# Hiding later keys: from mask matmuls on the scores to a minimum on the probabilities, with a new order of all steps

## Chip, cores and metric

One Trainium2 chip, 8 cores. The time is the device time in microseconds of the slowest core. Each core has a matmul engine (TensorE, PE), VectorE (DVE), ScalarE (ACT), GpSimd (POOL) and SyncE (SP), which issues most of the DMAs.

## The reference

A block of a transformer: layer norm, causal attention with rotary embedding, residual, layer norm, a linear layer with mixture-of-experts LoRA, residual. x is (2, 1024, 512), with 32 heads of 16.

```python
q = _apply_rotary((x @ wq).reshape(b, s, H, HD), cos, sin)      # k likewise; v without rotary
scores = jnp.einsum('bqhd,bkhd->bhqk', q, k) * scale
scores = jnp.where(causal[None, None], scores, jnp.finfo(scores.dtype).min)
probs = jax.nn.softmax(scores, axis=-1)
out = jnp.einsum('bhqk,bkhd->bqhd', probs, v).reshape(b, s, d)
x = x + out @ wo
# then: logits = xf @ W_router.T, the two best of 8 experts,
# out = xf @ W_base.T + b_base + 2 * sum over both of p * (xf @ A.T) @ B.T
```

## The kernel before

Four cores share one of the two batches. Each core holds all 1024 tokens of its batch as keys, in 8 blocks of 128, and owns every fourth token as a query: 32 queries in each block, 256 in all. Its own tokens come first in each block, so the query block i sees key blocks 0 to i, and only in the diagonal block is a part of the keys later than the query.

The 32 heads are worked through in 8 groups of 4. For a group g:

- **M g i a** (`max_scores`, L1015): raw scores of query block i (4 heads x 32 queries in partitions) against all its keys, 512 columns at a time, in one of two PSUM banks, plus one bf16 matmul (L1018) that adds the mask to the diagonal 128 columns. VectorE's **reduce** (L818, L820) takes the row maximum out of the bank. The matmul needs `q_diag`, which ScalarE builds in four **diagonal** steps (L670).
- **rows g** and **round g**: the maxima are transposed on TensorE, rounded by VectorE, and written by four DMAs from GpSimd's queue (L583) as one more row of the query stack, so that the score matmul subtracts them.
- **S g u** (`key_scores`, L1042): transposed scores (128 keys in partitions, queries of a pair of heads in columns), minus the maximum. There are 11 units a group: 8 of one matmul with 512 to 320 columns, two of two matmuls (key blocks 4 and 5), and one of four matmuls (key blocks 6 and 7). After the score matmuls of a unit stands one mask matmul for each of its key blocks (L1050, bf16, 64 or 128 columns): `mask_k` times a repeated identity adds -1e30 where the key is later than the query. There are three PSUM banks for S.
- **exp g u** (L690): ScalarE writes the probabilities of a unit to SBUF.
- **PV g b** (`times_v`, L1075): 16 matmuls with two key blocks' probabilities and V (with columns of ones for the denominator). It waits for the exps of its batch b. There are two probability buffers, so the first exp of a batch waits for the PV two before.
- **O g** copies the sums out of PSUM; **SEL d** (L1090) regroups numerators and denominators of two groups; VectorE does **invert** (L840) and **divide** (L845); **att high** and **att low** split the result in two parts, and **WO d** multiplies it with the output weights (L1102).

K, Q and V are projected four times 128 columns of weights (d = 0 to 3, two groups each) with split weights and tokens (three products, L963). K and Q go through **read** (L646, ScalarE), **swap**, **sine**, **cosine** (L787, L795, and L552 on GpSimd after the first three), **add** (L810), **high** (L659) and **low** (L560, GpSimd), and by DMA to DRAM and back into the stacks (**load g**). A `read` waits until `low` of the item two before it is done.

All engines run one list of steps, `PLAN`, written out by hand: each engine walks the list and does its own steps in that order, and semaphores join them. The list thus sets the order of every queue, SyncE's and GpSimd's DMA issues included. `load`, `low` (its stores) and `end_weights` are SyncE's; `end_weights` loads 3 MB for the output layer and the rest after all projections.

Then the tail, for two tiles of 128 queries (t = 0, 1): **x1 t** residual (L857), **stats3** (L861), **xn** (L927), **XT** transposes (L1111), **XT high** and **XT low** split them, **route** (L1120), **top two** (L868 ff.), **weigh**, **mix**, **HT**, **BASE** and **B** (L963), **y** (L948), and the store.

## Time and profile before

| what | value |
|---|---|
| device time, 3 runs | 196.59, 197.93, 199.28 us (median 197.93) |
| the profiled execution | 197.05 us, span of its slowest core (5) 195.0 us |
| spans of the eight cores | 191.7, 190.0, 192.9, 188.9, 189.2, 195.0, 190.9, 192.9 us |
| mean granted clock of TensorE | 0.947 to 0.972 |
| instructions | 3604; 1311 matmuls, 252 on VectorE |

The span goes from the first to the last instruction of the slowest core. A row's busy time is the time in which at least one of its instructions runs; matmuls overlap, so the mean duration of a matmul is longer than the time from one start to the next.

### The profile page before, as it was taken

What the parts mean: (1) busy time and instruction counts of PE and PEld (TensorE: products, weight loads), DVE (VectorE), ACT (ScalarE), POOL (GpSimd) and SP (SyncE); (2) the same over time, 40 slices, a digit from 0 to 9 for tenths busy, and PEclk for the clock granted to TensorE, in tenths of its full rate; (3) what the DMA queues carried; (4) which work ended last, traced back from release to release, by engine and by line L of the source; (5) the groups of instructions that cost most, each with busy time, mean ns of one, the idle gap of its engine ahead of it and who ended that gap; (6) DMA issues with size and microseconds to landing.
All of it is one profiled execution on the core that took longest, in us unless ns stands there. A gap on an engine that the chain in (4) does not pass through costs nothing.

```text
span 195.0 us, 3604 instructions; the slowest of 8 cores (188.9 to 195.0 us)
## 1 busy us (share of the span) xinstructions
PE 172.2 (88%) x1311; PEld 125.4 (64%) x1311; DVE 118.4 (61%) x252; ACT 95.6 (49%) x208; POOL 90.3 (46%) x110
## 2 busy tenths in 40 slices
...
GB/s 141 244 272 350 298 95 92 84 103 100 178 87 0 42 179 94 126 156 118 156 119 125 137 87 122 318 290 150 139 132 158 140 8 0 0 3 0 0 0 108
DMA packets 15776, 24.14 MB, mean 124 GB/s; under 512 B 3216, under 2 KB 8464, under 8 KB 15760
## 3 DMA queue, kind: packets, MB, share of 16 engines
...
q0 software_dynamic: 1024, 0.04, 0.4%
q8 instruction: 10, 0.16, 0.4%
q14 instruction: 6, 0.05, 0.1%
HBM read 18.11 MB, written 5.77 MB: 122 GB/s over the span
## 4 chain that ended last, share of the span: by engine, by line
PE 76%; DVE 9%; issue 4%; DMA 4%; ACT 3%; POOL 2%; SPq 0%; DVEq 0%; ACTq 0%; POOLq 0%
PE ps L963 27%; PE ps L1015 12%; PE ps L1042 12%; PE ps L1075 10%; DMA v_all<-x 4%; PE ps L1102 3%; PE ps L1090 3%; PE ps L1050 3%; PE ps L1018 2%; DVE small L763 2%; PE ps L972 2%; ACT q_diag L670 1%; PE ps L1120 1%; DVE v_all L773 1%; DVE xT L778 1%
## 5 line engine op out<-in xcount | busy, mean ns | idle before, releaser
L690 ACT ACTIVATE probs<-ps 128x384 f32<-128x384 f32 (+3 forms) x88 | 42.9, 522 | 34.4 <-PE ps L1050 20.3
L820 DVE TENSOR_REDUCE max_parts<-ps 128x1 f32<-128x512 f32 x64 | 36.1, 584 | 18.9 <-PE ps L1015 9.2
L583 POOL DMA_DIRECT2D query_stack<-max_rows x32 | 16.8, 532 | 52.9 <-DVE max_rows L831 52.9
L963 PE MATMUL ps<-xT,w_hl 128*128 128x512 f32 (+1 forms) x144 | 35.9, 385 | 3.5 <-ACT rot L646 2.7
L1015 PE MATMUL ps<-k_high,q_diag 128*128 128x512 f32 (+2 forms) x96 | 35.5, 404 | 3.1 <-issue 2.7
L1042 PE MATMUL ps<-query_stack,key_stack 113*128 113x512 f32 (+7 forms) x128 | 35.5, 356 | 1.9 <-issue 1.9
L963 PEld LDWEIGHTS ps<-xT,w_hl 128*128 128x128 f32 x144 | 25.1, 203 | 6.8 <-issue 3.6
L963 PE MATMUL ps<-w_hl,xT 128*128 128x512 f32 x96 | 26.2, 402 | 0.0
L1042 PEld LDWEIGHTS ps<-query_stack,key_stack 113*128 113x128 f32 x128 | 22.8, 198 | 4.1 <-issue 2.9
L1015 PEld LDWEIGHTS ps<-k_high,q_diag 128*128 128x128 f32 x96 | 18.5, 195 | 9.4 <-issue 4.9
L1075 PE MATMUL ps<-probs,v_all 128*32 128x96 f32 (+7 forms) x512 | 21.7, 300 | 0.0
L818 DVE TENSOR_REDUCE neg_max<-ps 128x1 f32<-128x128 f32 (+3 forms) x32 | 14.9, 486 | 10.2 <-PE ps L1018 9.9
L1050 PE MATMUL ps<-ident_q,mask_k 128*128 128x64 bf16 (+1 forms) x96 | 19.3, 214 | 0.0
L963 PEld LDWEIGHTS ps<-w_hl,xT 128*128 128x128 f32 x96 | 17.2, 190 | 2.9
L840 DVE RECIPROCAL rec<-ps 128x128 f32<-128x128 f32 x8 | 7.5, 945 | 14.8 <-PE ps L1090 14.8
L1075 PEld LDWEIGHTS ps<-probs,v_all 128*32 128x32 f32 x512 | 12.5, 112 | 4.5 <-issue 0.6
L646 ACT COPY rot<-ps 128x512 f32<-128x512 f32 (+1 forms) x12 | 6.2, 517 | 18.3 <-PE ps L963 9.4
L1050 PEld LDWEIGHTS ps<-ident_q,mask_k 128*128 128x128 bf16 x96 | 8.8, 99 | 9.6 <-issue 5.2
L1018 PE MATMUL ps<-mask_q,ident_b 128*128 128x128 bf16 x64 | 14.8, 232 | 0.0
L552 POOL TENSOR_TENSOR rot<-rot,tables 128x512 f32<-128x512 f32 (+1 forms) x9 | 11.4, 1261 | 6.9 <-DVE swapped L787 6.8
L670 ACT ACTIVATE q_diag<-q_high,cst 128x256 fp32r<-128x256 f32 x32 | 14.5, 508 | 0.0
L972 PE MATMUL ps<-cst,v_all 128*128 128x128 f32 x32 | 7.2, 377 | 7.1 <-ACT v_all L633 4.4
...
## 6 DMA issues: line engine op xcount, KB each, us to landing
...
```

Source lines behind the costliest of these rows:

```text
L552: nc.gpsimd.tensor_tensor(blocks(mine, kind), blocks(mine, kind), table(0, kind, c), ALU.mult).then_inc(cos_done, 1)
L583: nc.gpsimd.dma_start(dst.bitcast(F32), src.bitcast(F32)).then_inc(rows_loaded[s], 16)
L670: nc.scalar.activation(q_diag[:, g % 2, :, h], q_high[:, d % 2].bitcast(F32).rearrange("p (j t) -> p j t", j=NB), ACT.Copy, scale=head_of[ ...
L690: nc.scalar.activation(probs_of[b % 2][:, probs_at(u):probs_at(u) + cols], score_bank(g, u)[:, 0:cols], ACT.Exp, scale=SCALE).then_inc(exp ...
L818: nc.vector.tensor_reduce(neg_max[:, g, i:i + 1], src, AX.X, ALU.max, negate=True).then_inc(max_read, 1)
L820: nc.vector.tensor_reduce(max_parts[:, i - NB // 2, a:a + 1], src, AX.X, ALU.max).then_inc(max_read, 1)
L963: done = mm(out_ap, stationary(a), moving(b), start=first and p == 0, stop=last_of_group and p == 2)
L1015: last = mm(bank, q_diag[:, g % 2, i].rearrange("p h q -> p (h q)"), k_high[:, g // 2 % 2, a * CHUNK:a * CHUNK + n], start=True, stop=not ...
L1018: last = mm(bank[:, n - P:n], ident_b[:], mask_q[:], start=False, stop=True)
L1042: mm(bank[:, at:at + cols], key_stack[rows, s, pair, j * P:(j + 1) * P], query_stack[rows, s, pair, :, j * OWN:NQ], start=at == 0, stop=Fa ...
L1050: last = mm(bank[:, at:at + cols].rearrange("p (h q) -> p h q", h=heads)[:, :, 0:OWN], mask_k[:], ident_q[:, 0:heads], start=False, stop=j ...
L1075: last = mm(ps[2 * HD * h:2 * HD * (h + 1), O_BANK[g], j * OWN:NQ], v_all[:, j, g * GH + h], probs_of[b % 2][:, at:at + w], start=j == 0, ...
```

## The change

The mask matmuls of the scores (L1050) are gone, and with them `mask_k`, `ident_q` and two copies on VectorE. The score matmuls of a unit now each start and stop their own region. A new step **hide g j** on VectorE, one for each group and key block (64 in all), takes the minimum of the diagonal part of the probabilities (128 keys x 4 heads x 32 queries) and a constant that is 0 for later keys and 3e38 elsewhere. It waits for the last exp of its key block, and PV waits for the hides of both its blocks. The maxima's mask (L1018) stays. The constants shrink by 224 columns. The last two `att low` have a semaphore of their own.

```diff
+            def hide(g, j):
+                u = max(u for u in range(NU) if any(i == j for i, _ in UNITS[u][1]))
+                if (g, j) == (0, 0):
+                    dve.wait_ge(rest_of_consts, 16)
+                dve.wait_ge(exp_done, score_turn[g, u] + 1)
+                at, w = probs_column(j, 0), seen_by(j)
+                mine = probs_of[UNITS[u][0] % 2][:, at:at + GH * w].rearrange("p (h q) -> p h q", h=GH)[:, :, 0:OWN]
+                nc.vector.tensor_tensor(mine, mine, cap.unsqueeze(1).broadcast_to([P, GH, OWN]), ALU.min).then_inc(hidden_done, 1)
...
-                    nc.vector.tensor_copy(mask_k[:], cst[:, C_MK:C_MK + P])
-                    nc.vector.tensor_copy(ident_q[:].rearrange("p h q -> p (h q)"), cst[:, C_IQ:C_IQ + GH * OWN]).then_inc(consts_ready, 1)
...
                 for j, pair in items:
                     cols = 2 * seen_by(j)
-                    mm(bank[:, at:at + cols], key_stack[rows, s, pair, j * P:(j + 1) * P], query_stack[rows, s, pair, :, j * OWN:NQ],
-                       start=at == 0, stop=False, skip_group_check=True)
-                    at += cols
-                at = 0
-                blocks_here = sorted({j for j, _ in items})
-                for j in blocks_here:
-                    heads = 2 * sum(i == j for i, _ in items)
-                    cols = heads * seen_by(j)
-                    last = mm(bank[:, at:at + cols].rearrange("p (h q) -> p h q", h=heads)[:, :, 0:OWN], mask_k[:], ident_q[:, 0:heads],
-                              start=False, stop=j == blocks_here[-1], skip_group_check=True)
+                    last = mm(bank[:, at:at + cols], key_stack[rows, s, pair, j * P:(j + 1) * P], query_stack[rows, s, pair, :, j * OWN:NQ],
+                              start=True, stop=True)
                     at += cols
...
                 pe.wait_ge(exp_done, score_turn[g, mine[-1]] + 1)
+                pe.wait_ge(hidden_done, max(hidden_turn[g, j] for j in BATCHES[b]) + 1)
```

The list of steps has the same 799 steps as before and the 64 hides, in a new order throughout. These pieces are the ones spoken of below (`-` before, `+` after):

```diff
-    stats 0; stats 1; rstd 0; W K 0; norm_even 0; W_low K 0; rstd 1; T 0; norm_odd 0; T 1; T_high 0; W Q 0; T_high 1; norm_even 1;
-    stats 2; norm_odd 1; T_low 0; T_low 1; T 2; rstd 2; stats 3; norm_even 2; T_high 2; W_low Q 0; rstd 3; T_low 2; T 3; T_high 3;
+    stats 0; stats 1; rstd 0; norm_even 0; rstd 1; T 0; norm_odd 0; T 1; T_high 0; W K 0; T_high 1; W Q 0; norm_even 1; T_low 0;
+    stats 2; norm_odd 1; T_low 1; T 2; W_low K 0; rstd 2; W_low Q 0; stats 3; T_high 2; norm_even 2; rstd 3; T_low 2; T 3;
...
-    K 2 1 0; M 3 4 0; M 3 4 1; K 2 1 1; K 2 1 2; reduce 3 4 0; diagonal 4 1; sine K 2 0; round 2; cosine K 2 0; low Q 2 0;
+    rows 2; PV 1 0; M 3 4 1; K 2 1 0; K 2 1 1; K 2 1 2; S 1 5; M 3 5 0; low Q 2 0; load 2; load 3; cosine K 2 0; round 2;
...
-    K 3 0 1; S 1 10; high K 2 1; exp 1 8; exp 1 9; exp 1 10; diagonal 4 3; swap Q 3 0; reduce 3 7 0; K 3 0 2; M 3 7 1; PV 1 1;
-    M 4 0 0; low K 2 1; cosine Q 3 0; S 2 0; reduce 3 7 1; reduce 4 0 0; sine Q 3 0; add Q 3 0; rows 3; PV 1 2; PV 1 3; M 4 1 0;
+    K 3 0 3; S 2 0; M 3 7 1; high K 2 1; diagonal 4 1; read Q 3 0; exp 1 8; diagonal 4 2; exp 1 9; diagonal 4 3; reduce 3 6 1;
+    reduce 3 7 0; hide 1 4; hide 1 5; swap Q 3 0; PV 1 1; PV 1 2; M 4 0 0; exp 1 10; exp 2 0; read K 3 0; low K 2 1; cosine Q 3 0;
...
+    diagonal 5 1; diagonal 5 2; exp 2 3; reduce 4 1 0; load 4; end_weights; low Q 3 0; M 4 5 0; K 3 1 2; M 4 5 1; M 4 6 0;
...
-    exp 2 10; reduce 4 6 1; diagonal 5 2; diagonal 5 3; sine K 3 1; reduce 4 7 0; M 5 0 0; S 3 0; PV 2 2; add K 3 1; reduce 4 7 1;
+    reduce 4 5 0; hide 2 0; hide 2 1; reduce 4 5 1; reduce 4 6 0; add K 3 0; exp 2 4; diagonal 5 3; exp 2 5; read K 3 1; exp 2 6;
...
-    reduce 5 4 0; end_weights; reduce 5 4 1; exp 3 0; exp 3 1; exp 3 2; O 2 0 2; exp 3 3; high K 3 0; exp 3 4; PV 3 0; M 5 6 0;
...
-    reduce 7 7 1; S 6 0; S 6 1; S 6 2; exp 5 10; PV 5 3; rows 7; round 7; exp 6 0; exp 6 1; exp 6 2; S 6 3; WO 0 0 2; S 6 4;
-    PV 6 0; S 7 0; att_low 1 0 2; WT_low 7; WT_low 8; S 7 1; WO 1 0 2; S 7 2; S 7 3; S 7 4; PV 6 1; invert 2 1; divide 2 0 2;
-    att_low 2 0 2; S 7 7; WO 2 0 2; S 6 8; exp 7 7; PV 7 1; S 6 9; S 6 10; S 7 8; exp 6 8; O 7 0 1; exp 6 9; exp 6 10; exp 7 8;
-    O 6 1 2; WO 3 0 1; x1 0; PV 7 3; stats3 0; rstd3 0; O 7 1 2; SEL 3 1 2; xn 0; XT 0; invert 3 1; divide 3 1 2; XT_high 0;
-    att_high 3 1 2; XT_low 0; att_low 3 1 2; WO 3 1 2; x1 1; route 0; top_two 0; stats3 1; xn 1; weigh 0; mix 0; BASE 0 0;
-    BASE 0 1; XT 1; BASE 0 2; BASE 0 3; HT 0; rstd3 1; XT_high 1; HT_high 0; XT_low 1; route 1; HT_low 0; top_two 1; weigh 1;
+    PV 6 2; PV 6 3; WO 0 0 2; exp 7 8; exp 7 9; exp 7 10; hide 7 4; hide 7 5; WO 1 0 2; PV 7 2; hide 7 6; hide 7 7; invert 3 0;
+    divide 3 0 1; PV 7 3; att_high 3 0 1; O 6 1 2; O 7 1 2; SEL 3 1 2; att_low 3 0 1; invert 3 1; divide 3 1 2; att_high 3 1 2;
+    WO 2 0 2; WO 3 0 1; att_low 3 1 2; x1 0; stats3 0; rstd3 0; xn 0; WO 3 1 2; XT 0; XT_high 0; x1 1; stats3 1; XT_low 0;
+    route 0; xn 1; top_two 0; weigh 0; mix 0; XT 1; BASE 0 0; BASE 0 1; BASE 0 2; BASE 0 3; HT 0; rstd3 1; XT_high 1; HT_high 0;
```

## Rows read from the trace of the kernel before

**Rows 1.** The page, part 1: busy us, share of the span, instructions.
```profile
PE 172.2 (88%) x1311; PEld 125.4 (64%) x1311; DVE 118.4 (61%) x252; ACT 95.6 (49%) x208; POOL 90.3 (46%) x110
```
**Rows 2.** The page, part 4: chain that ended last, by engine and by line.
```profile
PE 76%; DVE 9%; issue 4%; DMA 4%; ACT 3%; POOL 2%; SPq 0%; DVEq 0%; ACTq 0%; POOLq 0%
PE ps L963 27%; PE ps L1015 12%; PE ps L1042 12%; PE ps L1075 10%; DMA v_all<-x 4%; PE ps L1102 3%; PE ps L1090 3%; PE ps L1050 3%; PE ps L1018 2%; DVE small L763 2%; PE ps L972 2%; ACT q_diag L670 1%; PE ps L1120 1%; DVE v_all L773 1%; DVE xT L778 1%
```
**Rows 3.** Windows: stretch, its length, busy per engine, granted clock, DMA share.
```profile
59.00:154.00 95.00, 86.85 (x782) 62.74 (x782) 57.02 (x116) 53.13 (x120) 38.94 (x47) 0.96 0.70 140
154.00:176.40 22.40, 21.57 (x244) 15.85 (x242) 6.36 (x14) 12.56 (x31) 7.80 (x10) 1.00 0.11 15
176.40:195.00 18.60, 13.73 (x59) 10.00 (x59) 11.17 (x39) 2.49 (x7) 4.15 (x5) 0.91 0.07 28
```
**Rows 4.** Timeline: start us, length us, instruction [idle before it, releaser].
```profile
91.51 0.59 ACT L646 COPY rot<-ps 128x512 f32<-128x512 f32 x1 [6.36 <-POOL low L560]
92.24 0.94 PE L963 MATMUL ps<-xT,w_hl 128*128 128x512 f32 x3 [2.67 <-ACT rot L646]
...
100.25 0.49 ACT L690 ACTIVATE probs<-ps 128x384 f32<-128x384 f32 x1 [2.25 <-PE ps L1075]
101.24 0.30 PE L1015 MATMUL ps<-k_high,q_diag 128*128 128x128 f32 x1 [1.11 <-issue]
...
115.47 0.30 PE L1015 MATMUL ps<-k_high,q_diag 128*128 128x128 f32 x1 [1.06 <-issue]
...
128.17 0.76 PE L1042 MATMUL ps<-query_stack,key_stack 113*128 113x512 f32 x1 [1.74 <-issue]
```
**Rows 5.** Windows of L1050 alone: PE busy, PEld busy, clock, DMA.
```profile
59.00:154.00 95.00, 14.86 (x74) 6.84 (x74) 0.96 0.70 140
```
**Rows 6.** Timeline of TensorE: masks between score units and before a PV.
```profile
160.30 0.50 PE L1042 MATMUL ps<-query_stack,key_stack 113*128 113x512 f32 x1
...
160.64 0.20 PE L1050 MATMUL ps<-ident_q,mask_k 128*128 128x64 bf16 x1
...
160.69 0.48 PE L1042 MATMUL ps<-query_stack,key_stack 113*128 113x512 f32 x1
...
172.18 0.29 PE L1050 MATMUL ps<-ident_q,mask_k 128*128 128x128 bf16 x2
...
172.40 0.38 PE L1075 MATMUL ps<-probs,v_all 128*32 128x64 f32 x16
```
**Rows 7.** Timeline of TensorE: six projection matmuls in a row.
```profile
31.17 1.52 PE L963 MATMUL ps<-w_hl,xT 128*128 128x512 f32 x6
```
**Rows 8.** L850 alone (min/median/max ns), the operation nearest to a hide.
```profile
L850 DVE TENSOR_TENSOR at_hl<-att,at_hl x2: 282/287/292, 172.8 to 178.3; 128x128 fp32r<-128x128 f32 x2
```
**Rows 9.** L795 alone (min/median/max ns), and timeline of one beside GpSimd's.
```profile
L795 DVE TENSOR_TENSOR swapped<-swapped,tables x12: 412/679/1383, 26.8 to 111.6; 128x512 f32<-128x512 f32 x8, 128x256 f32<-128x256 f32 x4
...
106.22 1.28 POOL L552 TENSOR_TENSOR rot<-rot,tables 128x512 f32<-128x512 f32 x1
106.67 1.38 DVE L795 TENSOR_TENSOR swapped<-swapped,tables 128x512 f32<-128x512 f32 x1
```
**Rows 10.** Timeline of the tail, XT 0 to route 1.
```profile
176.41 0.66 PE L1111 MATMUL ps<-cst,centred 128*128 128x128 f32 x4 [0.45 <-DVE centred L927]
...
179.25 0.69 DVE L857 TENSOR_TENSOR x<-ps,x_own 128x512 f32<-128x512 f32 x1 [0.65 <-issue]
...
180.71 0.17 DVE L868 TENSOR_REDUCE small<-ps 128x8 f32<-128x16 f32 x1 [0.77 <-PE ps L1121]
...
182.28 0.68 DVE L861 BATCH_NORM_STATS2 small<-x 128x6 f32<-128x512 f32 x1
...
183.22 0.49 DVE L927 TENSOR_SCALAR centred<-x,small 128x512 f32<-128x512 f32 x1
...
185.82 0.39 PE L1120 MATMUL ps<-ar_hl,xcT 128*128 128x272 f32 x1
```
**Rows 11.** Timeline of the prologue: ScalarE's copy of W K 0.
```profile
9.62 0.62 ACT L626 CAST w_hl<-v_all 128x512 fp32r<-128x512 f32 x1 [7.61 <-DMA v_all<-wk]
```

More of the change, by code:

```diff
@@ L146 @@
-    M 4 0 0; low K 2 1; cosine Q 3 0; S 2 0; reduce 3 7 1; reduce 4 0 0; sine Q 3 0; add Q 3 0; rows 3; PV 1 2; PV 1 3; M 4 1 0;
-    M 4 2 0; K 3 0 3; exp 2 0; read K 3 0; high Q 3 0; S 2 1; load 4; diagonal 5 0; round 3; reduce 4 1 0; low Q 3 0;
-    reduce 4 2 0; load 5; S 2 2; M 4 3 0; M 4 4 0; S 2 3; K 3 1 0; K 3 1 1; M 4 4 1; swap K 3 0; reduce 4 3 0; M 4 5 0; S 2 4;
-    K 3 1 2; reduce 4 4 0; O 1 0 2; exp 2 1; exp 2 2; exp 2 3; exp 2 4; cosine K 3 0; K 3 1 3; M 4 5 1; S 2 5; M 4 6 0; S 2 6;
@@ new lines @@
+    diagonal 2 1; diagonal 2 2; M 1 0 0; M 1 1 0; rows 0; V 4 0; V 4 1; M 1 2 0; M 1 3 0; round 0; reduce 1 0 0; reduce 1 1 0;
+    reduce 1 2 0; reduce 1 3 0; V 4 2; M 1 4 0; M 1 4 1; V 4 3; reduce 1 4 0; reduce 1 4 1; M 1 5 0; V 5 0; V 5 1; M 1 5 1;
+    M 1 6 0; reduce 1 5 0; reduce 1 5 1; reduce 1 6 0; V 5 2; M 1 6 1; S 0 0; S 0 1; M 1 7 0; reduce 1 6 1; reduce 1 7 0; M 1 7 1;
+    reduce 1 7 1; exp 0 0; copy_V 4; V 5 3; S 0 2; S 0 3; W_low Q 2; W_low K 3; load 1; W_low Q 3; low K 1 1; diagonal 2 3;
@@ new lines @@
+    exp 0 1; exp 0 2; exp 0 3; Q 2 0 0; M 2 0 0; S 0 4; S 0 5; M 2 1 0; M 2 2 0; Q 2 0 1; Q 2 0 2; hide 0 0; reduce 2 0 0;
+    reduce 2 1 0; reduce 2 2 0; hide 0 1; S 0 6; Q 2 0 3; M 2 3 0; S 0 7; M 2 4 0; PV 0 0; rows 1; M 2 4 1; M 2 5 0; V 6 0;
+    M 2 5 1; V 6 1; V 6 2; V 6 3; M 2 6 0; diagonal 3 0; exp 0 4; copy_V 5; diagonal 3 1; exp 0 5; exp 0 6; exp 0 7; read Q 2 0;
+    diagonal 3 2; reduce 2 3 0; reduce 2 4 0; swap Q 2 0; cosine Q 2 0; reduce 2 4 1; round 1; low Q 1 0; ones 1; reduce 2 5 0;
```

128 lines of the change are left out of this document (68 added, 60 removed).

## The prediction

> **What bounds the kernel now.** I read the busy shares first [rows 1]: TensorE is busy 88% of the span, VectorE 61%, ScalarE and GpSimd under 50%. The chain that ended last says the same by cause: 76% of it is TensorE, 9% VectorE [rows 2]. A share of the whole is no use for a stage, so I cut it into stages [rows 3]: after 59 us of projections and first maxima, 59 to 154 us (scores S 0 to S 5 interleaved with maxima M 2 to M 7), 154 to 176.4 us (S 6, S 7, output layer), and the rest (router, experts, store). In the second stage TensorE is busy 86.85 of 95 us, VectorE 57.0, ScalarE 53.1, GpSimd 38.9: TensorE sets the pace, and VectorE has 38 us to spare. That stage also holds the waits. Its mean granted clock is 0.96, which is some 7.6 us at the lower level (1.2 GHz against 2.4) and costs 3.8 us, and four of its stops on TensorE are 2.67, 1.11, 1.06 and 1.74 us long [rows 4].
>
> **What is removed.** 96 mask matmuls of L1050; 74 are in the second stage [rows 5] and so 22 in the third. Their busy time (19.3 us) overstates them, as matmuls overlap. What counts is from start to start. An S unit of 512 columns starts at 160.30, its mask at 160.64, and the next unit at 160.69 [rows 6]: 0.39 us per unit. Six 512-column matmuls without such a mask take 1.52 us, the last one about 0.40, so 0.22 us from start to start [rows 7]. The mask thus costs 0.16 us: 0.05 for itself, the rest because a weight load that a long matmul would have covered stands bare next to a short one. Two masks of 128 columns start at 172.18 and the next matmul at 172.40 [rows 6], 0.11 each. 64 x 0.16 + 32 x 0.11 = 13.8 us is the upper end. The lower end is the start-to-start time of the mask alone, 96 x 0.05 = 4.8 us, if the weight loads stay bare for another reason. I take 0.125 each, 12 us, near the upper end, as about a quarter of the units stand behind a maxima mask (L1018) that stays and bares the load anyway. Of it 74 x 0.125 = 9.3 us are in the second stage and 2.8 in the third. Two copies on VectorE go as well; TensorE is busy with projections then, 0.
>
> The Trainium skill's page "TensorE: Matmul & The Clock Gate", section "Back-to-back issue gap", gives for a lone gap columns / 2.4 + 2.5 ns, 29 ns for 64 columns and 56 for 128. As an estimate from that page the masks would be worth 3.7 us. The rows do not agree with it for these short ones between fp32 weight loads; it stands below as a rival.
>
> **What is added.** 64 `hide` operations on VectorE (128 partitions x 128 elements, both inputs and the result in SBUF, one input broadcast), each between the exps of a key block and its PV. The nearest row has the same size and places: L850, 287 ns [rows 8]. Below nothing is excluded, since it is new work. The other end is what GpSimd can do to it: an L795 of 512 elements at 106.67 took 1.38 us where the median of L795 is 0.68, while GpSimd's L552 ran from 106.22 to 107.50 [rows 9]. So up to 0.29 + 0.70 = 0.99 us each. I take 0.29 plus 0.08 for now and then: 0.37 us. 48 hides fall to groups 0 to 5, 17.8 us, and VectorE goes from 57.0 to 75 us in the second stage. TensorE's own work there is 86.85 - 9.3 = 77.5 us, and less where the halved clock goes away. The two are now level, and a hide that is late holds PV on TensorE and every maxima reduction queued behind it on VectorE, which in turn hold the next M (two banks).
>
> "SBUF — State Buffer" of the Trainium skill, section "SBUF: two separate sides", says that a VectorE instruction with two SBUF inputs and a GpSimd instruction that reads SBUF exclude one another for the whole instruction. By that rule, the trace agrees: 0.70 us of wait in the L795 above is what was left of the GpSimd instruction.
>
> **What is moved.** (a) The order around the four stops. 92.24 waits for `read K 2 1`, which waited 6.36 us for a low part on GpSimd [rows 4] that stood behind `round 2` (four DMA issues) and a cosine; the new order has low Q 2 0 and the cosine ahead of round 2. 101.24 (M 4 0) and 115.47 (M 5 0) wait for the last `diagonal`, which stood behind an exp that waited 2.25 us for PV (the L690 at 100.25); the new order has the diagonals ahead of it. 128.17 (S 4 0) waits for nothing that a row names; it follows the end weights' load, and DMA is the likely cause. The new order issues that load earlier, after load 4 and ahead of low Q 3 0 and load 5 on SyncE's queue, so it can now be late for round 3's rows and S 3 0 instead: I count nothing back for this one. (b) In the last score stage `WO 0`, `WO 1` and `WO 2` (18 matmuls x 0.22 = 4 us) leave the gaps between exps and go behind S 7 10. They then cover the last exps and hides, but the gaps between exps are bare. The masks' 2.8 us go there; stage sum 0. (c) In the tail x1 1, stats3 1 and xn 1 come ahead of top_two 0. Before, xn 1 began at 183.22 and route 1 at 185.82, 9.4 us after XT 0 at 176.41 [rows 10]. Between them VectorE did top_two 0 (180.71 to 182.28, 1.57), the statistics (0.68 and 0.26 more to 183.22), xn 1 (0.49) and mix. Now statistics and xn 1, with the residual (0.69) ahead of them, run while TensorE has XT 0, waits for its split, and does route 0; what they delay there is about 0.3 us, and the 1.43 us that statistics and xn 1 cost behind top_two go, as does WO 3 1 from between XT 0 and route 0 (3 x 0.22, and the 0.6 it was late): route 1 at about 9.4 - 1.4 - 1.3 + 0.3 = 7.0. Gain 2.4 us; the bounds are 0 (the bare wait in front of route 0 grows or the clock falls again) and 3.5. (d) In the prologue norm_even 0 no longer stands behind the copy of W K 0, which waited until 9.62 for its DMA [rows 11]. T 0 goes earlier, but T 1 and the second x tile hang on the same loads. Gain 0.7 us, bounds 0 and 1.5. The DMA queue is otherwise the same; consts shrink by 224 columns, 0.
>
> **The sum.** The second stage had 95 us: 86.85 busy, 8.15 idle. Now TensorE's work is 77.5, VectorE's 75. With two engines level I expect more small waits than before, not fewer: of the 8.15 us idle about 5 leave with the three named stops, and about 5 come anew from hides. So 77.5 + 8 = 85.5 us, a gain of 9.5 (lower end of the stage 80, upper 95). Together 9.5 + 0 + 2.4 + 0.7 = 12.6 us: span 182.4, and with the 2.05 us around the span (197.05 - 195.0) 184.4. The profiled run lay 0.9 us under the median shown, so **185.3 us**.
>
> **The rivals.** (1) The masks were cheap: by the start-to-start end of 4.8 us, and not all of it in a stage that TensorE bounds, the second stage gains 3 and not 9.3, the rest as above: 185.3 + 6.3, about 191.5. For it: 2.6% of the chain is L1050, 5.1 us [rows 2]. Against: the bare weight loads in rows 6. Chance 0.12. (2) The hides are in series with PV: 24 PVs of the stage each wait one hide and the hand-over, 0.4 us, 9.6 us. That takes all of the masks' gain, and leaves 3.1 and nothing from the stops: 197.9 - 3.1 = about 195. For it: VectorE is strictly in order and full; against: the order places one to three TensorE steps between exp, hide and PV. 0.12. (3) Slower: GpSimd holds the hides. At 0.99 us each VectorE's second stage is 57 + 47.5 = 104.5 us, plus the 4 that no engine fills: 108.5 for 95, net 13.5 - 3.1 = 10.4, about 208 us. It decides from (98 - 57) / 48 = 0.85 us per hide on. For it: GpSimd is busy 38.9 of the 95 us, 41%. Against: met by chance and half over, that is 0.41 x 0.35 = 0.14 us a hide, and less as its DMA issues in that time read little; 0.08 was taken. 0.08, and 0.01 for anything else. (4) Better: the order is clean, the clock stays whole, the stage takes 79 us: 178.5. 0.13. (5) That the masks stay can't be: L1050 is deleted, 0. The forecast has 0.54.
>
> **How the numbers follow.** The range goes from 178 (the better case) to 196 (rival 2); out of it are rival 3 and tails of the rest. This kernel's measurement can tell about 2%, 4 us, from no change. Faster by that, under 194.0, are the forecast, the better case and nearly all of rival 1: 0.78. Within it: rival 2 and a little of rival 1: 0.13. Slower than 201.9: 0.09.
>
> **What would show it.** No L1050; consecutive S units 0.22 to 0.30 us apart. A hide at 0.25 to 0.40 us mean; over 0.85 is rival 3. VectorE busy at about 132 to 138 us in all. The stops before M 4 0, M 5 0 and K 3 0 gone; M waiting for reductions or PV for hides a few tenths at a time. From XT 0 to route 1 about 7 us. Wrong is the forecast if S 0 0 to the end of M 7 takes over 91 us or if the granted clock of that stretch is under the 0.96 of before.

## The result, and the profile after

The changed kernel is slower: 212.26 us median of 4 runs (210.11 to 215.90) against 198.61 for the kernel before in the same session, a ratio of **1.072 [1.053, 1.092]**. Forecast were 185.3 us and faster. In some executions a die or a single core is granted a lower clock than the rest and the time is some per cent longer; all ratios, and all times from here on, are of executions without that (the changed kernel's median is then 211.5 us; of e5 and e9 one such execution remained), while the profiles of e9, e10 and e17 are of executions with it.

The page of the changed kernel's profiled run (210.11 us, span 208.3), with the parts that answer to [rows 1] and [rows 2], the clock line in 40 slices and the row of the hides:

```profile
PE 173.6 (83%) x1215; PEld 125.9 (60%) x1215; DVE 140.9 (68%) x314; ACT 95.6 (46%) x208; POOL 90.4 (43%) x110
...
PEclk9975898899996799999999589958589999999698
...
PE 58%; DVE 18%; DMA 10%; issue 6%; POOL 3%; ACT 3%; SPq 0%; DVEq 0%; POOLq 0%
...
L903 DVE TENSOR_TENSOR probs<-probs,cst 128x128 f32<-128x128 f32 x64 | 26.4, 437 | 17.3 <-ACT probs L697 16.8
```

TensorE's share of the chain fell from 76% to 58%, VectorE's doubled to 18% and DMA's went from 4% to 10%. TensorE has 96 matmuls fewer and is still busy 1.4 us longer: many of them ran at half clock (1.2 GHz, a granted clock of 0.50, instead of 2.4). The windows show it, from 59 us to 154 us as in [rows 3], and then from the last maxima matmul to PV 7 3, to XT 0, and to the end (PE, PEld, DVE, ACT, POOL busy, clock, DMA share, GB/s):

```profile
59.00:154.00 95.00, 79.44 (x598) 56.60 (x596) 63.11 (x141) 45.55 (x102) 35.05 (x41) 0.86 0.62 130
...
164.30:184.90 20.60, 18.29 (x208) 13.13 (x211) 12.41 (x28) 12.51 (x32) 8.13 (x10) 1.00 0.01 2
184.90:191.20 6.30, 4.29 (x48) 3.31 (x36) 3.94 (x9) 0.81 (x4) 0.48 (x1) 1.00 0.00 0
191.20:208.30 17.10, 12.33 (x56) 9.74 (x56) 10.11 (x36) 2.18 (x6) 3.92 (x5) 0.86 0.08 32
```

In the first window TensorE got through 598 matmuls where before it did 782 (74 of those were masks), and the clock was 0.86, not 0.96. Its timeline names four stops of more than two microseconds:

```profile
65.89 1.19 PE L1059 MATMUL ps<-query_stack,key_stack 113*128 113x512 f32 x2 [5.11 <-issue]
...
116.50 0.77 PE L1059 MATMUL ps<-query_stack,key_stack 113*128 113x512 f32 x1 [2.70 <-DMA query_stack<-max_rows]
...
135.01 0.47 PE L1059 MATMUL ps<-query_stack,key_stack 113*128 113x512 f32 x1 [3.50 <-issue]
...
145.99 0.58 PE L1032 MATMUL ps<-k_high,q_diag 128*128 128x256 f32 x1 [3.42 <-DVE max_parts L827]
```

They are the first S of groups 0, 3 and 4, each waiting for the rows of maxima of its group, and M 6 5 1. The first has this before it on the queues of SyncE (SPq) and GpSimd:

```profile
50.76 0.30 SPq L498 DMA_DIRECT2D key_stack<-k_parts  x1
...
53.88 2.30 POOL L590 DMA_DIRECT2D query_stack<-max_rows  x4 [2.21 <-DVE max_rows L838]
53.91 0.43 SPq L500 DMA_DIRECT2D query_stack<-q_parts  x1
```

Load 1 (eight transfers, 50.76 to 54.3) is issued right behind load 0, and rows 0, four transfers of 1 KB, from 53.88 on; the last lands at 65.8, 10.1 us after its issue, where the median of such a transfer is 4.7. M 6 5 1 has this before it:

```profile
140.63 3.73 POOL L608 TENSOR_TENSOR wo_hl<-raw_end,wo_hl 128x512 fp32r<-128x512 f32 x3
...
140.97 4.76 DVE L903 TENSOR_TENSOR probs<-probs,cst 128x128 f32<-128x128 f32 x1
...
144.32 1.26 POOL L608 TENSOR_TENSOR wb_hl<-raw_end,wb_hl 128x512 fp32r<-128x512 f32 x1
145.66 0.88 DVE L827 TENSOR_REDUCE max_parts<-ps 128x1 f32<-128x128 f32 x2
```

One hide took 4.76 us (4.5 to 4.8 on all eight cores). It began while GpSimd ran the first of four subtractions for the low parts of the end weights (WT low 0 to 3) and ended 0.15 us after the fourth; the reductions queued behind it, and M 6 5 1 waited for them.

**A bill for all cores.** For each core of a profiled run I take three parts of its span: TensorE's idle time from 24 us to its last matmul ("idle"), half of the time after 24 us that it was busy at 1.2 GHz, which is what the lower clock costs ("clock"), and what is left ("rest"). A change that takes work off TensorE shows in the rest. The medians of the eight cores:

| kernel | span | idle | clock | rest |
|---|---|---|---|---|
| before | 191.3 | 10.2 | 1.7 | 179.0 |
| changed | 206.9 | 23.1 | 13.4 | 170.6 |
| difference | +15.6 | +12.9 | +11.7 | -8.4 |

The gain on TensorE is there, in the rest; idle time and the clock together are nearly three times as large. The Trainium skill's page "TensorE: Matmul & The Clock Gate", section "HAM oscillation — how this bites in real kernels", prices time at the lower clock at half of it. The bill bears that out: over the kernel before and the seven below that have mask matmuls, clock costs of 1.7 to 11.0 us (medians) leave the rest at 178.4 to 179.8. The changed kernel's profile has one thing more that no other profile here has: on all eight cores, from about 33 us on, a stretch of 6.1 to 15.1 us with a granted clock of 0.81, in between the two levels. On core 4:

```profile
33.60:40.10 6.50, 5.40 (x24) 4.22 (x23) 4.95 (x9) 4.11 (x9) 4.00 (x4) 0.81 0.26 76
```

It is priced at the 0.19 that it lacks, 0.9 to 2.5 us a core, and is in the 13.4. What brought it on is open.

### The profile page after: what moved, and what is told of

Same layout as the page of the kernel before. It is cut to its first block, busy times and chain, and to the rows that moved or that the text cites. A ratio compares the mean times of both kernels' runs of the same rounds, so it can differ in the third digit from the quotient of the medians.

```text
span 208.3 us, 3499 instructions; the slowest of 8 cores (199.5 to 208.3 us)
## 1 busy us (share of the span) xinstructions
PE 173.6 (83%) x1215; PEld 125.9 (60%) x1215; DVE 140.9 (68%) x314; ACT 95.6 (46%) x208; POOL 90.4 (43%) x110
## 4 chain that ended last, share of the span: by engine, by line
PE 58%; DVE 18%; DMA 10%; issue 6%; POOL 3%; ACT 3%; SPq 0%; DVEq 0%; POOLq 0%
PE ps L980 19%; PE ps L1032 9%; PE ps L1085 9%; PE ps L1059 9%; DMA query_stack<-max_rows 7%; DVE probs L903 4%; DMA v_all<-x 3%; PE ps L1100 3%; PE ps L1115 2%; PE ps L1035 2%; DVE small L770 2%; PE ps L989 2%; POOL query_stack L590 1%; DVE neg_max L825 1%; DVE swapped L794 1%
## 5 line engine op out<-in xcount | busy, mean ns | idle before, releaser
L1032 PE MATMUL ps<-k_high,q_diag 128*128 128x512 f32 (+2 forms) x96 | 36.6, 421 | 5.2 <-DVE max_parts L827 3.4
L903 DVE TENSOR_TENSOR probs<-probs,cst 128x128 f32<-128x128 f32 x64 | 26.4, 437 | 17.3 <-ACT probs L697 16.8
L1059 PEld LDWEIGHTS ps<-query_stack,key_stack 113*128 113x128 f32 x128 | 22.5, 209 | 18.2 <-issue 13.7
L1032 PEld LDWEIGHTS ps<-k_high,q_diag 128*128 128x128 f32 x96 | 20.3, 214 | 12.1 <-DVE max_parts L827 5.1
L980 PE MATMUL ps<-w_hl,xT 128*128 128x512 f32 x96 | 27.1, 412 | 0.3 <-ACT v_all L686 0.3
L1085 PE MATMUL ps<-probs,v_all 128*32 128x96 f32 (+7 forms) x512 | 23.9, 317 | 2.2 <-DVE probs L903 1.6
L559 POOL TENSOR_TENSOR rot<-rot,tables 128x512 f32<-128x512 f32 (+1 forms) x9 | 10.7, 1192 | 30.4 <-DVE swapped L794 29.6
L825 DVE TENSOR_REDUCE neg_max<-ps 128x1 f32<-128x128 f32 (+3 forms) x32 | 15.0, 484 | 11.3 <-PE ps L1035 11.1
L1085 PEld LDWEIGHTS ps<-probs,v_all 128*32 128x32 f32 x512 | 13.5, 118 | 9.6 <-issue 3.5
L1035 PE MATMUL ps<-mask_q,ident_b 128*128 128x128 bf16 x64 | 15.9, 248 | 0.0
L567 POOL TENSOR_TENSOR low<-rot,k_high 128x512 fp32r<-128x512 f32 x8 | 10.3, 1293 | 12.6 <-ACT k_high L666 12.6
L1035 PEld LDWEIGHTS ps<-mask_q,ident_b 128*128 128x128 bf16 x64 | 6.7, 105 | 9.7 <-issue 8.3
L552 POOL TENSOR_TENSOR w_hl<-v_all,w_hl 128x512 fp32r<-128x512 f32 x8 | 10.8, 1363 | 0.0
```

The source lines that it names most:

```text
L825: nc.vector.tensor_reduce(neg_max[:, g, i:i + 1], src, AX.X, ALU.max, negate=True).then_inc(max_read, 1)
L903: nc.vector.tensor_tensor(mine, mine, cap.unsqueeze(1).broadcast_to([P, GH, OWN]), ALU.min).then_inc(hidden_done, 1)
L980: done = mm(out_ap, stationary(a), moving(b), start=first and p == 0, stop=last_of_group and p == 2)
L1032: last = mm(bank, q_diag[:, g % 2, i].rearrange("p h q -> p (h q)"), k_high[:, g // 2 % 2, a * CHUNK:a * CHUNK + n], start=True, stop=not ...
L1035: last = mm(bank[:, n - P:n], ident_b[:], mask_q[:], start=False, stop=True)
L1059: last = mm(bank[:, at:at + cols], key_stack[rows, s, pair, j * P:(j + 1) * P], query_stack[rows, s, pair, :, j * OWN:NQ], start=True, sto ...
```

## The experiments

Ratios are to the kernel before in the same session; where none can be given, its median stands instead. The time is that of the slowest core of eight; span, idle, clock and rest are medians over the cores of the profiled run, from the same bill. A "stop" is idle time of TensorE in front of one matmul, a "spell" a stretch at 1.2 GHz.

| run | time, ratio | span | idle | clock | rest |
|---|---|---|---|---|---|
| e1 old order, hides | 219.5, 1.120 [1.110, 1.131] | 215.2 | 29.8 | 10.9 | 173.0 |
| e2 new order, masks | 213.1, 1.086 [1.073, 1.100] | 206.7 | 15.9 | 11.0 | 179.1 |
| e3 load 1 late | 205.4, 1.050 [1.034, 1.065] | 200.7 | 18.2 | 9.5 | 171.8 |
| e4 no hides | 204.3, 1.045 [1.031, 1.059] | 198.1 | 18.4 | 9.9 | 170.8 |
| e5 rows first | 210.0 (before 195.2) | 197.1 | 18.4 | 7.6 | 171.9 |
| e6 e5, no reads | 198.1, 1.016 [1.004, 1.029] | 192.9 | 14.3 | 6.4 | 172.3 |
| e7 e5, gaps | 199.7, 1.026 [1.012, 1.041] | 194.2 | 15.3 | 5.8 | 173.1 |
| e9 e7, tail | 203.8 (before 195.2) | 197.3 | 16.5 | 7.3 | 173.3 |
| e8 masks, mended | 203.4, 1.036 [1.028, 1.044] | 198.7 | 10.7 | 8.5 | 179.0 |
| e12 hides, mended | 200.9, 1.023 [1.015, 1.032] | 196.0 | 16.3 | 8.1 | 171.4 |
| e10 before, mended | 196.9, 1.003 [0.994, 1.012] | 187.8 | 6.8 | 1.7 | 179.2 |
| e11 e10, rows first | 208.0, 1.060 [1.054, 1.066] | 202.7 | 14.7 | 9.1 | 178.4 |
| e13 end weights late | 197.9, 1.009 [1.004, 1.015] | 193.7 | 10.5 | 3.0 | 179.5 |
| e14 e13 with hides | 209.3, 1.067 [1.054, 1.080] | 206.1 | 23.5 | 8.4 | 174.4 |
| e15 e14, no reads | 206.0, 1.048 [1.028, 1.067] | 202.5 | 20.5 | 8.5 | 174.1 |
| e16 e13, after's tail | 202.5, 1.031 [1.018, 1.044] | 197.5 | 12.0 | 5.2 | 179.8 |
| e17 e13, rest last | 194.9, 0.995 [0.988, 1.002] | 191.1 | 9.5 | 2.3 | 179.8 |
| e18 e12, rest last | 208.6, 1.066 [1.055, 1.078] | 204.2 | 21.4 | 11.0 | 171.7 |

### e1 and e2: one half of the change each

```diff
 # e1: the changed kernel's code, the order of before
+    ...; exp g u; <two VectorE steps>; hide g j; ...
 # e2: mask matmuls of before, the order of after without the hides
```


> The changed code (no mask matmuls, 64 hides) in the order of the kernel before; each hide stands two VectorE steps behind the last exp of its key block. Theory A (the new order's queues are what costs: loads issued ahead of the rows, S 0 0, S 3 0 and S 4 0 waiting for DMA): this is well under the changed kernel's 212 us, 196 to 202 us, with waits before S 0 0 under 1 us. Rival B (the hides cost it, on a VectorE that GpSimd holds): it stays at 206 to 214 us, with hides of over 1 us.

> The new order with the mask matmuls of before and no hides. Theory A: as slow as the changed kernel or slower, 209 to 216 us, with the same 5 us stop before S 0 0 and stops of 2 to 4 us before S 3 0 and S 4 0. Rival B (hides cost it): close to before, 196 to 203 us.

Neither half is good, and the hides in the old order are worse than either theory had. The new order with the masks has the stops at S 0 0 (4.89 us), S 3 0 (2.13) and S 4 0 (4.45) and is 1.086; so the order loses by itself. The hides in the old order have none of these (on no core is one over 1.25 us), but M 6 5 1 waits 5.37 us behind hides of up to 5.70 us, and other M and PV stop for 1.3 to 3.5 us:

```profile
144.01 0.58 PE L1033 MATMUL ps<-k_high,q_diag 128*128 128x256 f32 x1 [5.37 <-DVE max_parts L828]
```

### e3 and e4: one suspect taken from the changed kernel

```diff
 # e3
-    W_low K 3; load 1; W_low Q 3; low K 1 1; diagonal 2 3;
+    W_low K 3; W_low Q 3; low K 1 1; load 1; diagonal 2 3;
 # e4: no hide steps, later keys stay visible
-                pe.wait_ge(hidden_done, max(hidden_turn[g, j] for j in BATCHES[b]) + 1)
```


> The changed kernel with one step moved: load 1 (8 DMAs on SyncE's queue) goes behind low K 1 1, as in the kernel before. Theory A: the stop of 5.1 us before S 0 0 goes to under 1 us, the lower clock after it goes too, 7 to 9 us less: 203 to 206 us. Rival (the rows of group 0 are late for GpSimd's own work, which follows them on its queue, and not for the load): no change, 210 to 214 us, the stop stays.

> The changed kernel without its 64 hides; the later keys are not hidden, all else is in place and in order. Theory B (hides cost it): 10 us or more less, 198 to 202 us, and the stop of 3.5 us before M 6 5 1 gone. Theory A: 3 to 6 us less, 206 to 209 us, the stops before S 0 0, S 3 0 and S 4 0 stay.

Load 1 behind low K 1 1 takes the stop at S 0 0 away and 6.1 us with it (211.5 to 205.4), more than the stop's 5.1. The spell went too: in the changed kernel seven of eight cores fall to 1.2 GHz between 63 and 67 us, right behind that stop, and here none does. Without hides the stop at M 6 5 1 goes and 7.2 us with it. The stops at S 3 0 and S 4 0 (2.5, and 3.9 or 4.9 us) stay in both. The rest differs by 1 us between e3 and e4: apart from waits the hides cost TensorE next to nothing.

### e5, e6, e7: transfers and GpSimd

```diff
 # e5, in load_stacks
+                if g >= 1:
+                    sp.wait_ge(rows_loaded[(g - 1) % STACKS], 64 * ((g - 1) // STACKS + 1))
 # e6 = e5, and for WT low
-                    nc.gpsimd.tensor_tensor(low_of, raw, high.bitcast(F32), ALU.subtract).then_inc(end_low, 1)
+                    nc.gpsimd.memset(low_of.bitcast(F32), 0.0).then_inc(end_low, 1)
 # e7 = e5, WT low 1 to 9 behind hides 4 0, 4 1, 4 2, 4 4, 5 0, 5 1, 5 4, 6 1, 6 3
+                    if done:
+                        pool.wait_ge(hidden_done, hidden_turn[done[-1][1:]] + 1)
```


> The changed kernel, and SyncE issues the load of head g only once the four row transfers of head g-1 have landed. Theory A (the new order puts the loads ahead of the rows in the DMA engines, and the row matmuls wait for them): the stops at S 0 0 (5.1 us), S 2 0, S 3 0 (2.7) and S 4 0 (3.5) shrink to under 1 us each, the half-clock spells that follow them go too, and the time is 200 to 204 us, ratio 1.02 to 1.035. Rival B (the rows are late for reasons of their own, the loads only change which transfer is last): the row stops stay above 2 us or turn into equal stops of the M matmuls that need the held-back loads, 206 us or more, ratio 1.04 or more.

> As e5_rows_first, and GpSimd's ten subtractions for the low parts of the end weights write zeros instead and read nothing (those low parts are left out of the result). Theory A (the hide of 4.77 us was held by GpSimd, which ran these subtractions back to back from 140.6 to 145.6 us): no hide over 1.5 us, the stop at M 6 5 1 (3.4 us) and the half-clock spell behind it are gone, 3 to 5 us below e5_rows_first, ratio lower by 0.015 to 0.025. Rival B (the hide waits for something else, and the stop at M 6 5 1 is VectorE's load): a hide of over 4 us stays, time within 1 us of e5_rows_first.

> As e5_rows_first with the whole computation, and each of the GpSimd subtractions for the end weights' low parts 1 to 9 stands behind another hide and waits until that hide is done, so that no two of them run with a hide waiting between them. Theory A (only a chain of GpSimd operations holds a hide for long, a single one costs at most its own 0.5 to 0.7 us): the longest hide falls from 4.8 to under 1.4 us, no stop at M 6 5 1, time within 1 us of e6_wt_low_no_read. Rival B (any GpSimd operation beside a hide costs the same whichever way they are arranged): excess of the hides over 0.29 us each stays at 9 to 10 us in sum and the time is that of e5_rows_first.

In e5 no S 0 of a group stops for over 1 us on its slowest core, and the median core is 9.8 us faster than the changed kernel's. The time itself missed the 200 to 204 us, because one core of eight is the time: spans go from 194.5 to 208.1, and the slowest has a hide of 4.25 us and M 6 7 0 4.97 us late. This row (min/median/max ns of the hides on the slowest core) is that of e5:

```profile
L904 DVE TENSOR_TENSOR probs<-probs,cst x64: 228/293/4247, 62.7 to 183.3; 128x128 f32<-128x128 f32 x64
```

The same row of e6, where GpSimd writes as many elements in the same places but reads none:

```profile
L904 DVE TENSOR_TENSOR probs<-probs,cst x64: 228/291/568, 62.6 to 170.9; 128x128 f32<-128x128 f32 x64
```

On the median core 4.2 us less, and 12 us less in time against e5's one execution, for ten GpSimd operations that stopped reading. The longest hide on any core is 0.86 us here; in e5 it is 3.8 to 4.3 us on every core. That is the hold, shown. In e7, with the whole computation, the longest hide is still 2.85 us and the excess over 0.29 us 6.2 us in sum: once one subtraction holds a hide, the next ones, whose hides are done, follow and hold it on. Its time of 199.7 lies 1.6 us above e6, so neither theory had it whole. On their slowest cores all three share a stop of 3.6 to 4.0 us at S 3 5 that I had not foreseen: ScalarE's WT 0 waits 5.9 us for the end weights, which now come later.

### e9 and e16: the tail

```diff
 # e9 = e7, and
+    S 6 4; WO 0 0 2; ... S 7 4; WO 1 0 2; ... PV 7 0; WO 2 0 2; ... PV 7 2; O 6 1 2; WO 3 0 1; PV 7 3; x1 0; ...
 # e16 = e13 without WO 0 and WO 1 among S 6 and S 7, and with the changed kernel's steps from PV 7 0 on
```


> As e7_gaps, with the tail in another order: WO 0 and WO 1 during heads 6 and 7, WO 2 between PV 7 0 and PV 7 2, WO 3 0 right behind them, and the residual, statistics, transpose and route of token tile 0 ahead of the last SEL, WO 3 1 and tile 1. Theory A (the changed kernel's 6.3 us from PV 7 3 to XT 0, against 2.4 before, is matmuls of WO that stand in front of XT 0): XT 0 comes 2.5 to 3 us after PV 7 3 and the whole is 2 to 4 us under e7_gaps. Rival B (the tail's length is set by the chain of the last tile: invert 3 1, divide, WO 3 1, x1 1, route 1): route 1 comes no earlier and the time is within 1 us of e7_gaps.

> e13_end_weights_late with the tail of the changed kernel from PV 7 0 on (no hides): WO 0 and WO 1 behind PV 6 3, WO 2, WO 3 0 and WO 3 1 between PV 7 3 and XT 0. Theory A (the new tail is the longer one, against the prediction's gain of 2.4 us): from PV 7 3 to B 1 19 us against 16.7 in e13, time 1 to 3 us above e13. Rival B (the matmuls of WO only change places, what stands behind PV 7 3 is saved before it): within 1 us of e13.

In e9 XT 0 came 2.3 us after PV 7 3 as expected, but from S 6 0 to S 7 0 took 9.5 us instead of 6.4 on the slowest core, with a stop of 1.6 us in front of WO 0 on every core (it waits for a low part from GpSimd), and the one execution lies 4 us above e7: both theories missed. e16 is the clean comparison: from PV 7 3 to B 1 takes 18.7 to 19.1 us against 16.0 to 16.1 in e13, and the time is 4.6 us above it (3.8 on the median core). The new tail is the longer one by 2.7 to 3.0 us.

### e8 and e12: the new order, mended, with masks and with hides

```diff
 # both: e5's wait, and
-    diagonal 6 3; WT 0; ... exp 3 5; WT 1; ... exp 3 10; WT 2; WT 3;
+    diagonal 6 3; ... exp 3 10; WT 0; WT 1; WT 2; WT 3;
 # e12: hides; WT low 1 to 9 wait behind hides 4 0, 4 3, 4 7, 5 1, 5 5, 5 6, 5 6, 6 1, 6 3
```


> The new order with the mask matmuls and without the hides (as e2_new_order_masks), each load behind the rows of the head before it (as e5_rows_first), and ScalarE's WT 0 and WT 1 moved down to WT 2, where the end weights have landed. Theory A (what the new order costs beyond the hides is the order of the DMA queues): no stop over 1.6 us between 24 us and PV 7 3, 10 to 13 us below e2_new_order_masks, ratio 1.00 to 1.03. Rival B (the order of the steps on TensorE and VectorE itself is the worse one): ratio stays at 1.05 or more though the row stops are gone.

> The changed kernel with everything found so far mended: loads behind the rows (as e5_rows_first), WT 0 and WT 1 down to WT 2 (the stop of 3.9 us at S 3 5 that e5, e6 and e7 share stands behind ScalarE, which waits 5.9 us for the end weights), and the ten GpSimd subtractions each set and waiting behind a hide that has over 1.3 us to the next. Theory A (DMA order, GpSimd's hold and the clock behind their stops are the whole loss): no stop over 1.6 us between 24 us and PV 7 3, longest hide under 1.6 us, 194 to 197 us, ratio 0.985 to 1.00, that is 2 to 5 us below e8_masks_mended, what 74 mask matmuls less 64 hides are worth. Rival B (without mask matmuls the second stage is bound by VectorE and the time saved on TensorE returns as waits for it): within 1 us of e8_masks_mended.

e8 has one stop left of those named, 3.68 us at S 4 0 on its slowest core (2.4 to 4.3 on all eight), and behind it a spell of 17.1 us at half clock, as long as any in these profiles:

```profile
128.01 0.76 PE L1044 MATMUL ps<-query_stack,key_stack 113*128 113x512 f32 x1 [3.68 <-issue]
```

The window of that spell (columns as above):

```profile
127.70:144.80 17.10, 16.79 (x104) 9.97 (x104) 6.61 (x13) 7.23 (x15) 9.58 (x10) 0.50 0.68 154
```

e12 is 2.5 us faster than e8 (2.7 on the median core), where I had said 2 to 5; but the intervals of the two ratios overlap, and its 1.023 is above the 0.985 to 1.00 of theory A. Its bill shows why so little: 7.6 us less rest, 5.6 us more idle time, from stops of 2.71 us at S 4 0, 1.59 at PV 4 2, 2.59 at S 5 0 and 1.73 at S 7 0. Neither is faster than before.

### e10, e11, e13, e17: the kernel before, mended

```diff
 # e10
-    exp 1 8; exp 1 9; exp 1 10; diagonal 4 3;
+    exp 1 8; exp 1 9; diagonal 4 3; exp 1 10;      (5 2, 5 3, 7 2, 7 3, copy V 5 alike)
+    low Q 2 0; cosine K 2 0; round 2;              (stats3 1, xn 1 ahead of top two 0)
 # e11 = e10 + e5's wait
 # e13 = e10 without the stats3 1 and xn 1 move, WT 0 and WT 1 behind exp 4 4, low K 3 0 and 3 1 ahead of WT low 0, and at the end weights
+                    sp.wait_ge(rows_loaded[4 % STACKS], 64 * (4 // STACKS + 1))
 # e17 = e13, the transfers to bias and x_own issued after load 7
```


> The kernel before, mask matmuls and all, with single steps moved: diagonals 4 3, 5 2, 5 3, 7 2, 7 3 and copy V 5 ahead of the exponentials they stood behind on ScalarE, low Q 2 0 and cosine K 2 0 ahead of round 2 on GpSimd, stats3 1 and xn 1 ahead of top two 0. Theory A (the named stops are worth their idle time and the clock behind them, 5 us as the prediction had it): stops at K 3 0 0 (2.67 us), M 4 0 0 (1.11) and M 5 0 0 (1.06) go, 190 to 193 us against 196 to 198, ratio 0.965 to 0.985. Rival B (another wait stands right behind each): the stops move, ratio 0.99 to 1.01.

> As e10_before_mended, and each load waits for the rows of the head before it, as in e5_rows_first. Theory A (the stop of 1.74 us at S 4 0 is rows 4 behind the end weights in the DMA engines): it goes as well, 1.5 to 3 us below e10_before_mended. Rival B (the loads, held back, come late themselves): a stop at the first S of a head or at the end weights' first reader of over 1.5 us, time as e10_before_mended or above.

> The kernel before with the steps moved as in e10_before_mended (its order of the tail left as it was), and the end weights are issued only when rows 4 have landed, with their ScalarE copies WT 0 and WT 1 behind exp 4 4. Theory A (on the cores where e10 was slow, rows 4 came 2.1 us late behind the end weights and 17.1 us at half clock followed that one stop at S 4 0): no stop over 0.7 us at S 4 0 on any core, no half-clock spell between 30 us and PV 7 3 on the slowest core, 189 to 192 us, ratio 0.96 to 0.975. Rival B (the 17 us spell is not tied to the stop): spans of the cores spread as in e10 (185.5 to 198.8), 195 us or more.

> e13_end_weights_late with the bias and the 16 slices of x_own issued after load 7 instead of right behind the end weights (in e13 SyncE issued nothing but them from 124.2 to 132.6 us, and load 6 with its stop of 1.4 to 7.4 us at S 6 0 stands behind). Theory A (the stop only went to the next transfer in SyncE's queue): no stop over 1 us at S 4 0 or S 6 0 on any core, spans of all cores 184 to 190 us, 188 to 191 us in all, ratio 0.95 to 0.97, faster than before and than the changed kernel. Rival B (the stop at S 6 0 is load 6 behind the end weights themselves or behind the stores of K 3): it stays at over 1 us, ratio 0.99 or more.

In e10 the stops at K 3 0 0, M 4 0 0 and M 5 0 0 are gone, one of 1.1 us at M 3 6 1 is new, and the median core gains 3.5 us. The run gains nothing, for one core: in all four executions core 7 is the slowest (192.8 to 198.8 us, over medians of 187.8 to 189.3). All eight cores of the profiled one, and the stretch 124 to 141 us of core 7 and then of core 0:

```profile
core 0: 185.5 us, clock 0.963
core 1: 190.2 us, clock 0.955
core 2: 190.4 us, clock 0.946
core 3: 185.9 us, clock 0.972
core 4: 185.7 us, clock 0.972
core 5: 188.8 us, clock 0.963
core 6: 186.7 us, clock 0.954
core 7: 198.8 us, clock 0.914
```

```profile
124.00:141.00 17.00, 17.00 (x127) 11.29 (x126) 6.29 (x12) 8.05 (x18) 9.52 (x10) 0.52 0.73 171
```

```profile
124.00:141.00 17.00, 16.96 (x187) 12.12 (x190) 11.52 (x23) 13.51 (x32) 14.24 (x15) 1.00 0.71 153
```

Core 7 stopped for 2.14 us at S 4 0, then did 127 matmuls where core 0 did 187. In e13 the end weights give way to rows 4 and no core stops at S 4 0. But SyncE then issues them, bias and x_own until 132.6 us, load 6 stands behind, and S 6 0 stops for 1.4 to 7.4 us. e17 takes bias and x_own out of that place; the stop at S 6 0 shrinks to 2.7 us at most, one of 1.3 to 3.4 us at S 7 0 is new, and the time, 0.995, is that of before. In e11 every load gives way, and M 4 3 0 stops 4.06 us and S 4 2 5.63; ahead of them GpSimd waits 9.46 us for the store of a low part, and ScalarE 6.81 us for the end weights. In these three the stop went to the next transfer in SyncE's queue.

### e14, e15, e18: hides in the mended orders

```diff
 # e14 = e13's order, e1's hides, e7's wait, WT low spaced out
 # e15 = e14 with e6's memset
 # e18 = e12 with e13's wait, bias and x_own after load 7
```


> e13_end_weights_late without mask matmuls and with the 64 hides, each two VectorE steps behind the last exponential of its block; GpSimd's subtractions for the end weights stand and wait behind hides with no other hide near. Theory A (once the transfers and GpSimd are out of the way, taking the mask matmuls away pays): 1 to 5 us below e13, ratio 0.935 to 0.96. Rival B (VectorE and the PV matmuls that wait for hides eat what TensorE gains; with the stops the clock falls too): at or above e13, stops at PV matmuls or at M matmuls of over 1 us, ratio 0.97 or more.

> As e14_before_order_hides, and the ten subtractions for the end weights' low parts write zeros and read nothing (those low parts are left out of the result). Against e14 it shows what GpSimd's hold still costs there, against e13 what 74 mask matmuls less 64 hides are worth without it. Theory A: hides at 0.29 to 0.31 us in the mean, 0 to 2 us below e14 and 3 to 6 us below e13. Rival B: as e13 or above, because the hides' own 18.6 us of VectorE and their place ahead of the reductions cost what the masks did.

> e12_hides_mended with the end weights issued once rows 4 have landed, and bias and x_own after load 7. Theory A (the stops of 2.7 us at S 4 0, 2.6 at S 5 0 and 1.7 at S 7 0 are transfers behind these ones): they go with their 20 us at half clock, 189 to 194 us, ratio 0.96 to 0.985, and against e17 it tells which is better in a clean queue, hides in the new order or mask matmuls in the old. Rival B (with hides these stops are VectorE's, which runs late): they stay, within 1.5 us of e12, ratio 1.015 or more.

Rival B each time. e15 has no operation of the end weights to hold a hide and loses 8 us to e13 all the same; its stops are VectorE's and ScalarE's:

```profile
95.42 0.44 PE L1037 MATMUL ps<-k_high,q_diag 128*128 128x384 f32 x1 [1.78 <-DVE max_parts L832]
118.30 0.30 PE L1037 MATMUL ps<-k_high,q_diag 128*128 128x128 f32 x1 [1.80 <-ACT q_diag L682]
130.78 0.96 PE L1037 MATMUL ps<-k_high,q_diag 128*128 128x512 f32 x2 [1.41 <-DVE max_parts L832]
140.12 0.46 PE L1037 MATMUL ps<-k_high,q_diag 128*128 128x256 f32 x1 [1.53 <-DVE max_parts L832]
```

The first of them is still a hold, by other GpSimd operations, the low part of K and a product of the rotary step (2.5 us on all eight cores):

```profile
91.75 1.30 POOL L569 TENSOR_TENSOR low<-rot,k_high 128x512 fp32r<-128x512 f32 x1
...
91.94 2.49 DVE L908 TENSOR_TENSOR probs<-probs,cst 128x128 f32<-128x128 f32 x1
...
93.01 1.26 POOL L561 TENSOR_TENSOR rot<-rot,tables 128x512 f32<-128x512 f32 x1
```

So e15 does not show hides without GpSimd's hold, as its expectation wanted. With 10 us more idle time and 5.5 us more at the clock, the 5.4 us less rest are no gain. In e18 ScalarE waits 5.14 us for the end weights and S 4 3 stops 4.86 us behind it.

## Why the prediction was wrong, step by step

**Masks: right in kind, too large.** The rest of the bill is 179.0 to 179.1 with masks (e2, e8) and 170.6 to 173.3 without (the changed kernel, e3 to e7, e9, e12, e18) in the new order, and 179.0 and 179.5 against 173.0 to 174.4 in the old (before and e13, against e1, e14 and e15). So 96 masks cost 5 to 8 us, 0.05 to 0.09 us each, not 0.125 and 12 us. The step that failed is the 0.22 us of [rows 7] as the time of a score matmul without a mask. In the changed kernel two 512-column score matmuls and what follows them start like this:

```profile
154.53 0.73 PE L1059 MATMUL ps<-query_stack,key_stack 113*128 113x512 f32 x2
155.10 1.89 PE L1100 MATMUL ps<-out_raw,cst 128*128 128x256 f32 x8
```

That is 0.57 us for two. Over the eight cores at full clock such a matmul takes 0.31 us to the start of the next score matmul in the median of 38, with a mask between 0.36 in the median of 56 ([rows 6] shows one of 0.39); only in front of a maxima matmul is it 0.23 against 0.36. A mask thus cost 0.05 us in one place and 0.13 in the other. The lower bound was the better end for most of them. The rival with the cheap masks was right about this term, yet not about the time.

**Hides: the failing step is the upper end, "up to 0.29 + 0.70 = 0.99 us each".** It lets a hide meet one GpSimd operation and no more, and rival 3 was to decide by a mean of 0.85 us. The median, 0.29 us, is that of [rows 8]; the mean is 0.44, against 0.37 in the sum and the 0.25 to 0.40 named as a sign, and VectorE is busy 140.9 us, above the 132 to 138 named. What decided is not the mean but one hide of 4.77 us. I had read [rows 9] as a wait for what was left of one operation (0.83 us were left, the wait was 0.70). A hold can go on through several in a row. It ends 0.15 to 0.16 us after the end of one of them, often where GpSimd has nothing more to do; but the hide of 4.25 us in e5 got in after three subtractions with the fourth right behind, so what lets it in is open. The Trainium skill's page "SBUF — State Buffer", section "SBUF: two separate sides", says that whichever of the two instructions starts first has the shared ports for its whole length, and that a VectorE instruction with two SBUF inputs meets this only against a GpSimd instruction that reads SBUF. The trace agrees with the second (e6); as to the first, the hide waited not for one of them but for four in a row. So rival 3's mechanism came, without the mean that it was priced by. Priced: 7.2 us (e4). Once the rows are in time it is 2.9 us (e7) and 4.2 (e6) on the median core; the 10 and 12 us in time rest on e5's single execution.

**Stops: the three named ones went, as stated** (no stop at K 3 0 0, M 4 0 0 or M 5 0 0 of over 1 us). The failing step is beside them: "I count nothing back" for the end weights' load, "it can now be late for round 3's rows and S 3 0", which I saw and priced at zero, and load 1 ahead of rows 0, which I did not look at; "the DMA queue is otherwise the same" was false. In idle time alone, they cost 5.11 us at S 0 0, 2.70 at S 3 0 and 3.50 at S 4 0 on the slowest core, 11.3 in all, and "about 5 come anew from hides" was 3.42 at M 6 5 1. The second stage, from the stop at S 0 0 to the last maxima matmul, so has 15.6 us of idle time on that core where the sum had 8.

**Clock: left at its old price.** I took 3.8 us for before and nothing new. It is 11.7 us more on the median core, nearly as much as the idle time. Over the 160 core profiles here 312 of 321 spells between 45 us and the tail begin at a stop of TensorE of over 1 us. Behind a stop of 1 to 2 us there was a spell in 93 of 279 cases, behind one of 2 to 3 us in 69 of 83, and behind one of over 3 us in 155 of 159. In the kernel before, six cores had a spell behind the stop of 2.67 us of [rows 4] and two had none. A stop must be priced with its spell, 3.4 to 17.1 us at half speed.

**Stage b, "0"; tail, "2.4".** From the start of the last maxima matmul to XT 0 went from 23.6 us (152.8 to 176.4) to 26.9, since WO 2, WO 3 0 and WO 3 1 stand bare between PV 7 3 and XT 0, 6.3 us against 2.4. From XT 0 to route 1 it takes 7.96 us, where I said 7.0 and [rows 10] had 9.4. But the core of [rows 10] falls to half clock in this stretch (at 179.2 us), and the other seven take 8.8. The changed kernel takes 7.6 us at full clock, on one core, and 7.9 to 9.1 on the seven that have a spell there. So the tail proper gave 1.2 us, not 2.4, and five cores lost even that to the clock; the stage ahead of it cost 3.3, and e16 shows a loss of 2.7 to 3.0 us from PV 7 3 to the end. The prologue's 0.7 us did not come either: M 0 0 0 starts at 38.5 us against 37.3.

**The whole stage.** S 0 0 to the start of the last maxima matmul takes 98.4 us (65.9 to 164.3) at 0.87, against the 91 and 0.96 that I named as the point where the forecast is wrong.

**The sum also took one core for eight.** The time is that of the slowest, and a stop that hits one core alone sets it: e5 and e10 gained 9.8 and 3.5 us on the median core of their profiles and little or nothing in time.

Left open: whether hides can beat masks in an order made for them. e12 is 2.5 us faster than e8, but e15 8 us slower than e13, and the hides of e14 and e15 were placed by one rule, not one by one. Why a 1 KB transfer issued beside a load takes 10 us was not taken apart, only that moving the load away ends it. What e10's remaining stop is worth alone was not isolated.
